# Small matrices applied last, t on partitions, and a first tile in float32

### What does this kernel compute?

```python
W = weights[condition]                        # (64, 32, 32), 16 matrices to choose from
x = x + einsum('bct,bcd->bdt', x, W)          # first layer, mixes the channels of each b
base_out = einsum('bti,oi->bto', x, W1) + b1  # second layer: 512 x 512, here t is the channel
A = lora_As[adapter_mapping]                  # (64, 512, 16)
Bm = lora_Bs[adapter_mapping]                 # (64, 16, 512)
x = x + base_out + 2 * einsum('btr,bro->bto', einsum('bti,bir->btr', x, A), Bm)
```

### Which lines change?

The two layers' sums are reordered. For each tile z = x (W + I) + the adapter part is computed from x itself, and the block-diagonal small matrices, which mix only rows of one batch entry, multiply z last (`mix`): three 512-column products of float32r parts of M and z. The float32 `x1_of` products go. x and W are laid out in memory with t on partitions, so W is no longer transposed on TensorE, and x is split directly after its load; the lookup indices come from memory as well. GpSimd splits the small matrices (`split_m`), ScalarE and VectorE split z by halves. Tile 0 is computed in float32, from W as it lands, and its B isn't split; the last tile is mixed in float32, by halves. In each period ScalarE and VectorE take B's split last. x, A and B have three buffers each. On SyncE's queue A of tile 0 stands ahead of W's second half. In the names, z takes the place of y in PSUM, and the loops are unrolled.

```diff
-    WARM_UP = 9
+    WARM_UP = 10
+    NX = 3
+    NA = 3
+    NB = 3
+    X0, W_AT, X1 = 0, 1, 1 + KC
+    PIECES = ((0, 2), (2, 3), (3, 5), (5, 6))
+    PIECE_OF_W = (0, 1, 2, 2)
+    PIECE_OF_X1 = 3
...
+            def load_first(n):
+                at = slice(*PIECES[n])
+                sp.dma_start(first_sb[:, at, :], first[:, at, :]).then_inc(first_loaded[n], 16)
...
+            load_first(0)
+            sp.dma_start(ids_p_sb[:, :], ids_of_p).then_inc(ids_p_loaded, 16)
+            load_first(1)
+            sp.wait_ge(ids_loaded, 16)
+            load_a(0)
+            load_first(2)
+            load_first(PIECE_OF_X1)
+            load_a(1)
+            load_x(2)
+            sp.dma_start(w0_raw[:, :, :], w0).then_inc(w0_loaded, 16)
+            load_a(2)
+            load_x(3)
+            for u in range(1, TILES):
+                if u + 2 < TILES:
+                    load_a(u + 2)
+                if u == 1:
+                    sp.dma_start(bias_sb[:, :], bias.rearrange("(a o) -> a o", a=1).broadcast_to([P, O])
+                                 ).then_inc(bias_loaded, 16)
+                    load_x(4)
+                if u + 4 < TILES:
+                    load_x(u + 4)
+                if u >= 2:
+                    store_y(u - 2)
+            store_y(LAST - 1)
...
+            def gather_b(u):
+                s = u % NB
+                if u >= NB:
+                    pool.wait_ge(b_gathered[s], 16 * (u // NB))
+                if u == NB:
+                    pool.wait_ge(lora_done, 2)
+                elif u > NB:
+                    pool.wait_ge(b_ready, u - NB)
+                pool.tensor_copy(b_index_slot[s][:, :], b_index[:, u:u + 1]).then_inc(b_index_copied, 1)
+                pool.wait_ge(b_index_copied, u + 1)
...
+            def split_m(u):
+                s = u % 2
+                pool.wait_ge(m_raw_ready, u + 1)
+                if u >= 2:
+                    pool.wait_ge(y_computed, u - 1)
+                pool.tensor_copy(m_hi[s][:, :], m_raw[s][:, :]).then_inc(m_hi_ready, 1)
+                pool.wait_ge(m_hi_ready, u + 1)
+                pool.tensor_tensor(m_lo[s][:, :], m_raw[s][:, :], m_hi[s][:, :], ALU.subtract).then_inc(m_ready, 1)
+            for u in range(NB):
+                gather_b(u)
+            for u in range(LAST):
+                split_m(u)
+                if u + NB < TILES:
+                    gather_b(u + NB)
...
+            def build_m(u):
+                s = u % 2
+                if u >= 2:
+                    act.wait_ge(m_ready, u - 1)
+                act.load(conds, ids_sb[0:1, B + u * J:B + (u + 1) * J])
...
+                    last = act.copy(m_raw[s][q, q], w0_raw[:, bass.ds(slots[j], 1), :])
+                last.then_inc(m_raw_ready, 1)
...
+            def round_z(u, half):
+                act.wait_ge(lora_done, 2 * u + half + 1)
+                if u >= 2:
+                    act.wait_ge(y_computed, u - 1)
+                act.copy(z_hi[u % 2][:, cols(half)], z_of(u, half)).then_inc(z_hi_ready, 1)
...
             round_w(0)
             round_w(1)
             round_w(2)
+            round_x(1)
+            act.wait_ge(a_loaded[0], 16 * J)
+            act.copy(a0_sb[:, :, :].rearrange("p k (j r) -> p k j r", j=J),
+                     a_raw[0][:, :, :, :].rearrange("p j k r -> p k j r")).then_inc(a0_ready, 1)
+            round_a(1)
+            round_w(KC - 1)
+            round_x(2)
+            round_a(2)
+            act.wait_ge(m_zero, 2)
+            act.wait_ge(w0_plus_i, 1)
+            build_m(0)
+            round_z(0, 0)
+            round_z(0, 1)
+            round_b(1)
+            for u in range(2, LAST):
+                round_h(u - 1)
+                round_x(u + 1)
+                round_a(u + 1)
+                build_m(u - 1)
+                for half in range(2):
+                    round_z(u - 1, half)
+                round_b(u)
...
+            def rest_z(u, half):
+                dve.wait_ge(z_hi_ready, 2 * u + half + 1)
+                nc.vector.tensor_tensor(z_lo[u % 2][:, cols(half)], z_of(u, half), z_hi[u % 2][:, cols(half)],
+                                        ALU.subtract).then_inc(z_ready, 1)
...
             rest_w(0)
             rest_w(1)
+            add_identity(2)
+            add_identity(3)
             rest_w(2)
+            rest_x(1)
+            rest_a(1)
             rest_w(3)
+            dve.wait_ge(mask0_step, 3)
+            mask_ht(0)
+            dve.wait_ge(w0_loaded, 16)
+            nc.vector.tensor_tensor(w0_raw[:, :, :], w0_raw[:, :, :],
+                                    ident[0:C, 0:C].rearrange("p (a d) -> p a d", a=1).broadcast_to([C, S0, C]),
+                                    ALU.add).then_inc(w0_plus_i, 1)
+            rest_x(2)
+            rest_a(2)
+            rest_z(0, 0)
+            rest_z(0, 1)
+            rest_b(1)
             dve.wait_ge(mask_ready, 1)
+            for u in range(2, LAST):
+                rest_h(u - 1)
+                rest_x(u + 1)
+                rest_a(u + 1)
+                mask_ht(u - 1)
+                if u == 2:
+                    dve.wait_ge(bias_loaded, 16)
+                finish_y(u - 2)
+                for half in range(2):
+                    rest_z(u - 1, half)
+                rest_b(u)
...
-            def x1_of(u, s, n, first=False):
-                pe.wait_ge(x_loaded[s], 16 * (n + 1))
-                pe.wait_ge(m_ready, u + 1)
-                if not first:
-                    pe.wait_ge(x1_ready, u - 1)
-                for k in range(KC):
-                    last = nc.tensor.matmul(x1_ps[s][:, k * P:(k + 1) * P], x_sb[s][:, chunk_of_t(k)],
-                                            m_blocks[s][:, :], start=True, stop=True)
-                last.then_inc(x1_computed, 1)
...
+            def lora(u, half):
+                pe.wait_ge(ht_ready, u + 1)
+                if u == 0:
+                    pe.wait_ge(b_gathered[0], 16)
+                    nc.tensor.matmul(z_of(0, half), ht0_sb[:, :], b_raw[0][0:JR, cols(half)], start=False,
+                                     stop=True, skip_group_check=True).then_inc(lora_done, 1)
+                    return
+                pe.wait_ge(b_ready, u)
+                for b_part in (b_hi, b_lo):
+                    last = nc.tensor.matmul(z_of(u, half), ht_sb[u % 2][:, :], b_part[u % 2][:, cols(half)],
+                                            start=False, stop=True, skip_group_check=True)
+                last.then_inc(lora_done, 1)
+            def mix(u):
+                s = u % 2
+                pe.wait_ge(z_ready, 2 * u + 2)
+                pe.wait_ge(m_ready, u + 1)
+                if u >= 2:
+                    pe.wait_ge(y_ready, u - 1)
+                nc.tensor.matmul(y_ps[s][:, :], m_hi[s][:, :], z_hi[s][:, :], start=True, stop=False,
+                                 skip_group_check=True)
+                nc.tensor.matmul(y_ps[s][:, :], m_lo[s][:, :], z_hi[s][:, :], start=False, stop=False,
+                                 skip_group_check=True)
+                nc.tensor.matmul(y_ps[s][:, :], m_hi[s][:, :], z_lo[s][:, :], start=False, stop=True,
+                                 skip_group_check=True).then_inc(y_computed, 1)
+            def mix_last(half):
+                pe.wait_ge(m_raw_ready, LAST + 1)
+                pe.wait_ge(z_copied, half + 1)
+                if half == 0:
+                    pe.wait_ge(y_ready, LAST - 1)
+                nc.tensor.matmul((y_ps[LAST % 2], y_last)[half][:, cols(half)], m_raw[LAST % 2][:, :],
+                                 z_sb[:, cols(half)], start=True, stop=True,
+                                 skip_group_check=True).then_inc(y_computed, 1)
+            def first_chunk(k):
+                pe.wait_ge(w_plus_i, k + 1)
+                for half in range(2):
+                    nc.tensor.matmul(z_of(0, half), x_of(0)[:, k, :], w_raw(k)[:, cols(half)], start=k == 0,
+                                     stop=k == KC - 1, skip_group_check=True)
+            pe.wait_ge(first_loaded[0], 16)
+            for k in range(KC):
+                first_chunk(k)
+            pe.wait_ge(a0_ready, 1)
+            for k in range(KC):
+                last = nc.tensor.matmul(ht_ps[0:JR, 0:P], a0_sb[:, k, :], x_of(0)[:, k, :], start=k == 0,
+                                        stop=k == KC - 1, skip_group_check=True)
             last.then_inc(main_done, 1)
+            for u in range(1, LAST):
+                wait_main(u)
+                main_chunk(u, 0, 0)
+                main_chunk(u, 0, 1)
+                if u >= 2:
+                    mix(u - 2)
+                    transpose_h(u - 1)
+                main_chunk(u, 1, 0)
+                main_chunk(u, 1, 1)
+                lora(u - 1, 0)
+                lora(u - 1, 1)
+                main_chunk(u, 2, 0)
+                main_chunk(u, 2, 1)
+                main_chunk(u, 3, 0)
+                main_chunk(u, 3, 1).then_inc(main_done, 1)
```

(244 more changed lines are left out.)

408 lines of the change are left out of this document (135 added, 273 removed).

### Where does the old version spend its time?

One profiled execution on the slowest core, in us unless ns is written; L12 is line 12 of the kernel. 1 busy time (PEld: TensorE's weight loads), 2 busy tenths in 40 slices (PEclk: granted clock), 3 DMA queues, 4 the chain that ended last, 5 costly groups with the idle time before them and its releaser, 6 DMA issues.

```text
span 105.0 us, 2383 instructions
## 1 busy us (share of the span) xinstructions
PE 97.2 (93%) x617; PEld 93.9 (89%) x617; DVE 50.3 (48%) x131; ACT 45.0 (43%) x151; POOL 21.6 (21%) x50
## 2 busy tenths in 40 slices
PE   6806999999999999999999999999999999999980
PEld 2205999999999999999999999999999999999970
DVE  3005584355361809091826455362709090827661
ACT  3205749080817254443527180817263443523300
POOL 4057300402213030404040302103030404030000
PEclk9997559999999999999999999999999999999999
DMA  0398744366474557473735556565546564423222
GB/s 2 117 302 275 204 137 157 96 152 208 121 211 130 146 133 208 150 197 119 202 135 154 195 154 201 139 192 130 187 123 181 140 199 151 109 100 100 100 100 100
DMA packets 16615, 16.15 MB, mean 154 GB/s; under 512 B 10722, under 2 KB 10978, under 8 KB 16610
## 3 DMA queue, kind: packets, MB, share of 16 engines
q1 hardware_dynamic: 15184, 11.87, 37.6%
q0 software_dynamic: 1280, 4.20, 14.6%
q10 hardware_dynamic: 146, 0.03, 0.1%
HBM read 11.90 MB, written 4.19 MB: 153 GB/s over the span
## 4 chain that ended last, share of the span: by engine, by line
PE 87%; DMA 7%; DVE 2%; issue 1%; ACT 0%; ACTq 0%; DVEq 0%
PE y_ps L525 49%; PE x_ps L518 28%; PE y_ps L555 7%; DMA w_nat<-in_L_cond_W 7%; PE ht_ps L547 2%; PE y_ps L574 2%; DVE w_all L414 1%; DVE w_nat L409 0%; ACT m_blocks L321 0%; DVE y_sb L470 0%; DVEq L57 0%; ACTq L313 0%; ACTq L321 0%; DVEq L468 0%; DVEq L407 0%
## 5 line engine op out<-in xcount | busy, mean ns | idle before, releaser
L525 PE MATMUL y_ps<-wa,x_hi 128*128 128x288 f32 (+2 forms) x256 | 55.0, 305 | 0.0
L525 PEld LDWEIGHTS y_ps<-wa,x_hi 128*128 128x128 f32 x256 | 40.7, 190 | 0.0
L525 PE MATMUL y_ps<-wa,x_lo 128*128 128x288 f32 (+2 forms) x128 | 37.7, 295 | 0.0
L518 PE MATMUL x_ps<-m_blocks,x_sb 128*128 128x128 f32 x128 | 32.4, 400 | 0.7 <-ACT m_blocks L321 0.7
L518 PEld LDWEIGHTS x_ps<-m_blocks,x_sb 128*128 128x128 f32 x128 | 31.1, 327 | 1.0 <-issue 1.0
L525 PEld LDWEIGHTS y_ps<-wa,x_lo 128*128 128x128 f32 x128 | 24.1, 188 | 0.0
L451 DVE TENSOR_TENSOR ht_sb<-ht_ps,own_mask 128x128 fp32r<-128x128 f32 x16 | 4.7, 291 | 38.0 <-PE ht_ps L547 37.8
L328 ACT CAST x_hi<-x_ps 128x512 fp32r<-128x512 f32 x16 | 9.4, 585 | 24.2 <-PE x_ps L518 24.2
L275 POOL DMA_INDIRECT b_raw<-in_L_cond_lora_Bs,b_index_slot x16 | 15.9, 994 | 11.7 <-issue 6.8
L321 ACT COPY m_blocks<-w_all 32x32 f32 x64 | 13.8, 215 | 6.3 <-DVE w_all L414 5.7
L271 POOL COPY b_index_slot<-b_index 128x1 uint32 (+1 forms) x16 | 3.0, 189 | 55.5 <-DVE b_lo L437 54.1
(11 more groups left out here) (35 smaller groups left out, 40.2 us busy)
## 6 DMA issues: line engine op xcount, KB each, us to landing
x_sb<-in_x SPq DMA_DIRECT2D x16, 256.0 KB, 2.8
out<-y_sb SPq DMA_DIRECT2D x15, 256.0 KB, 2.0
a_raw<-in_L_cond_lora_As SPq DMA_DIRECT2D x64, 32.0 KB, 2.3
w_nat<-in_L_cond_W SPq DMA_DIRECT2D x2, 512.0 KB, 7.3
b_raw<-in_L_cond_lora_Bs,b_index_slot POOLq DMA_INDIRECT x16, 3.4
bias_sb<-in_L_cond_b SPq DMA_DIRECT2D x1, 256.0 KB, 3.4
out<-y_sb SPq DMA_DIRECT2D x2, 128.0 KB, 1.8
w_all<-in_L_cond_weights SPq DMA_DIRECT2D x1, 64.0 KB, 7.0
```

The lines of the kernel that those rows point to most:

```text
L518: last = nc.tensor.matmul(x1_ps[s][:, k * P:(k + 1) * P], x_sb[s][:, chunk_of_t(k)], m_blocks[s][:, :], start=True, stop=True)
L525: last = nc.tensor.matmul(target, (x1_lo if lo_x else x1_hi)[s][:, k * P:(k + 1) * P], weights(lo_w), start=(k == 0 and not lo_x and not l ...
```

### How fast was the old version?

| what | value |
|---|---|
| time, median of 3 runs | 106.06 us (105.57 to 106.32) |
| span of the profiled execution | 105.0 us |
| PE busy | 97.2 us (93%) |
| DVE busy | 50.3 us (48%) |
| ACT busy | 45.0 us (43%) |
| POOL busy | 21.6 us (21%) |
| chain of waits, PE's share | 87% |
| moved by DMA | 16.15 MB, mean 154 GB/s |

### Faster or slower?

Change in run time: -16.7%.

| what | before | after |
|---|---|---|
| time, median | 106.03 us (105.57 to 106.32) | 88.11 us (87.97 to 88.44) |
| ratio | | 0.8326 (0.8286 to 0.8367) |
| span of the profiled execution | 105.0 us | 86.7 us |
| PE busy | 97.2 us | 79.9 us |
| DVE, ACT, POOL busy | 50.3, 45.0, 21.6 us | 59.8, 51.9, 32.5 us |

What follows compares the result with a forecast made beforehand. TensorE was taken to bound the kernel, VectorE close behind. 14.5 (start) + 4.1 (tile 1) + 59.2 (13 periods) + 6.0 (last tile) + 4.1 (end) = 87.9 us of span, about 1.1 more measured: 89.0 us, 8 in 10 between 86.0 and 93.0.

Steps and rivals of the forecast that it cites:

- The removal of x1's 1.84 us a tile: Each period on TensorE: dropping x1's four float32 products takes 1.84 us off the 5.6 us.
- The mixing, three float32r products of 512 columns, at 3 x 0.235 us: Mixing z after the adapter step on TensorE: 0.70 us a tile, priced by columns from the 288-column product.
- The period at 4.55 us: Each of 13 mid-run tiles: 4.46 us of TensorE, VectorE close behind, with waits between them; 59.2 us in all.
- tile 1's start at 14.5 us: Start of the kernel: tile 0, the A product and the splits of W and x done by 14.5 us.
- 4.1 us for it: Tile 1, without mixing and with a float32 adapter step, takes 4.1 us.
- the landing of the first 512 KB: Start of the kernel: tile 0 can begin when these have landed, near 7.6 us.
- the 6.9 us that were forecast: From tile 0's start near 7.6 us to tile 1's at 14.5 us: tile 0's passes, A product, splits.
- dip of the clock: Start of the kernel: the granted clock, 0.63 from 8 to 12 us before, was expected to dip again.
- my lower bound of 0.23 us: Tile 0's 16 passes of 256 columns: each between 0.23 us, as x1's pass, and twice that.
- The end: Last tile with two mixes 6.0 us, then last copy, float32 mixing, bias and store 4.1 us.
- The way to no gain: Serial loop around z keeps periods at 5.6 plus 0.3 us: some 106.5 us; within 1% 0.02, slower 0.01.
- The 1.1 us that I added: Whole kernel: measured times lie about 1.1 us above the profiled span, taking 87.9 to 89.0 us.

### Why was the prediction right in its size and wrong in its cause?

**What made the kernel faster.** The main cause is that TensorE no longer loads strided weights. Before, the four float32 products of the first layer loaded every fourth position of x, a step of 16 bytes, as weights; after the change every operand that is loaded as weights is contiguous. With only that slice made contiguous (which changes what is computed, but neither the number nor the shape of the products), the kernel before took 91.27 us instead of 105.9. That is 14.6 us, where the whole change brought 17.9 us. The strided load took 329 ns and the contiguous one 192 ns; the eight passes of a tile (two for each float32 product) fell from 1.84 to 0.89 us. The reverse experiment agrees: with the mixing made of four such float32 products the new kernel took 91.09 us with contiguous weights and 106.02 us with the same stride put in. The Trainium skill, in "Advanced Engine Details and Errata", section "SBUF Cachelines", states that SBUF has 16-byte cachelines and that touching a different one at each access costs performance. By that rule a step of four float32 values is penalized, and these loads agree, 329 against 192 ns. That the lines are the mechanism isn't shown: no step other than four values was tried.

**The removal of x1's 1.84 us a tile: right as a number, wrong as an account.** The prediction took 1.84 us off each period for the first layer's four float32 products and put 0.70 us on for the new mixing, as if that were what the order and the format are worth. Mixing last in float32r takes 0.69 us, but the old products with contiguous weights take 0.89 us, and a single float32 product of 512 columns 0.86 us. In the periods the new order and format are worth 0.17 us a tile beside the stride (4.657 us with the contiguous slice, 4.483 after the change), not 1.15. The rows to stop at were the weight loads of the trace before, 327 ns on average in x1's products against 190 in the main product's:

```profile
L518 PEld LDWEIGHTS x_ps<-m_blocks,x_sb 128*128 128x128 f32 x128 | 31.1, 327 | 1.0 <-issue 1.0
L525 PEld LDWEIGHTS y_ps<-wa,x_hi 128*128 128x128 f32 x256 | 40.7, 190 | 0.0
```

The view lists the same shape and type for both, though the main product's values are float32r. The format could have been the reason; the float32 products with contiguous weights, which load in 192 ns, show that it wasn't.

**The mixing, three float32r products of 512 columns, at 3 x 0.235 us: right.** It measured 3 x 0.23 us.

**The period at 4.55 us, TensorE's 4.46 and something for VectorE close behind: 0.07 us too long.** The period is 4.48 us, TensorE busy in all of it, VectorE in 3.57, ScalarE in 3.06 and GpSimd in 1.87 us. When the mixing was made one float32 product, 0.17 us longer, the period grew by 0.16 us, as it should where TensorE alone bounds.

**The start: two terms that were off and cancelled.** I forecast tile 1's start at 14.5 us and 4.1 us for it, 18.6 us in all; that tile 2 began at 18.41 us is luck. Tile 1 began at 12.4 us. I had put the landing of the first 512 KB, and with it the start of tile 0, near 7.6 us. But the first identity was added to W at 4.63 us, and tile 0 began at 5.30:

```profile
4.63 0.29 DVE L415 TENSOR_TENSOR first_sb<-first_sb,ident 128x128 f32<-128x128 f32 x1 [2.96 <-DMA first_sb<-in_first]
5.30 2.37 PE L584 MATMUL z_ps<-first_sb 128*128 128x256 f32 x8
9.41 1.99 PE L584 MATMUL z_ps<-first_sb 128*128 128x256 f32 x8 [1.74 <-DVE first_sb L415]
```

From there to tile 1 it took 7.1 us, about the 6.9 us that were forecast, but made up differently: no dip of the clock, which I had expected, and a gap of 1.74 us until the rest of W was there, which I hadn't. Its second eight passes of 256 columns took 1.99 us, 0.25 us each, near my lower bound of 0.23 us; that bound was the price of x1's pass, half as wide and slowed by its strided weights, so this nearness is luck too. The granted clock stayed at 1.00 through the whole start. TensorE idled 3.1 us ahead of that dip in the old kernel (4.97 to 8.06 us); now it goes from the warm-up straight into tile 0 at 5.3 us, and its gap of 1.7 us (7.67 to 9.41 us) brought no dip. Tile 1 then took 6.0 us up to tile 2's start at 18.41 us: TensorE waited 1.33 us there for z of tile 0 to be split, which stood on ScalarE behind A of tile 2 (landed at 15.4 us) and the first small matrices. Splitting z of tile 0 ahead of them took the time from 88.11 to 87.32 us and the profiled span from 86.7 to 85.6 us. I had no wait in tile 1's term. The other 0.6 us by which it was too short are work of TensorE: the float32 adapter step took 1.1 us, where a float32r one takes 0.5.

**The clock as part of the start.** In the old kernel seven more warm-up products kept the clock at 1.00 and brought the median from 105.95 to 105.23 us, and the profiled span from 105.0 to 103.9. But three executions of the unchanged old kernel had a mean granted clock of 1.00 too and took 105.95 to 106.02 us, so even this small gain isn't shown to be the clock's. Up to the adapter step of tile 1 the change gained 28.68 - 21.04 = 7.6 us. Of these the two profiled executions give 28.68 - 27.59 = 1.1 us to the extra warm-up, and no run shows more for the clock; the contiguous slice alone brought 28.68 - 24.51 = 4.2 us, in a run whose clock dipped to 0.57 from 8 to 12 us but was 1.00 again from 12 to 15.5 us, where the old kernel had 0.50, so that a part of the clock's share is in it. The remaining 3 us or so go to the missing transposes, the earlier beginning of tile 0 and the loading order together, which no run takes apart.

**The end: right.** I forecast 6.0 us for the last tile and 4.1 us behind it; it measured 5.9 (76.77 to 82.7 us) and 4.0 us.

**The way to no gain, in which the steps of ScalarE, VectorE and GpSimd around z form a serial loop,** didn't come about: in the period from 48.42 us the last part of z is split at 49.39 us, and TensorE has work until 50.8 us before the mixing needs it.

The sum was 87.9 us of span against 86.7, and 89.0 us against 88.11. The 1.1 us that I added for the difference between time and span was too small: it set a median against the span of another, longer execution, while within one execution the time lies 1.7 to 1.8 us above its span (88.44 and 86.7 us). The forecast was right by a term for the periods whose size was read correctly from rows, and whose cause was not understood. The float32 form of tile 0, the place of B's split, A of tile 0 ahead of W's second half and the unrolled loops weren't tried alone; beside the stride, all that is new in the change together is worth 91.27 - 88.11 = 3.2 us. Between the two profiled executions (89.4 and 86.7 us) it is 24.51 - 21.04 = 3.5 us at the start and 2.1 us in twelve periods, less 2.9 us given back behind them.

### What carries over to other kernels?

Before pricing a product by its format or its columns, set its weight load beside another load of the same shape in the same trace: 327 against 190 ns there pointed at the layout, and one changed line showed 14.6 us. Lay tensors out so that what is loaded as weights lies contiguous; what a stride costs on another operand no run here shows. When a large rewrite gains about what was forecast, put the old form back inside the new kernel: the forecast can be right for another reason.

### What did the runs show that I had not expected?

- Float32 weights of 128 columns at a step of 16 bytes load in 329 ns against 192 ns contiguous, and the pass spacing goes from 0.11 to 0.23 us. As the columns streamed are the same in both, it is the load that sets the slower pace.
- The same step didn't slow the old kernel's transposes of W as much. By the order of their operands in the code they too load every fourth value of float32 rows as weights, in a median of 222 ns (210 with more warm-up and the clock at 1.00), and with the clock held up eight of them took 0.95 us, 0.12 us each. They aren't free of a cost: the one transposition a tile with contiguous weights loads in 139 ns, though among other products and not in a row. Each transposition has one record where a float32 product has two. Why the stride costs one form so much more than the other stays open.

```profile
L574 PEld LDWEIGHTS y_ps<-ident,w_nat x16: 197/222/250, 8.1 to 13.4; 128*128 128x128 f32 x16
```

and, as output<-inputs, count, us busy and mean ns of one, the contiguous one:

```profile
L547 PEld LDWEIGHTS ht_ps<-ident,h_split 128*128 128x128 f32 x16 | 2.2, 139 | 0.0
```

- One float32 product of 512 columns (0.86 us, two passes), four of 128 columns with contiguous weights (0.89 us) and three float32r products of 512 columns (0.69 us) lie within 0.2 us of each other, all for one 128 x 128 matrix against 512 columns.
